# Causal attention written out unit by unit in a new order, with a rearranged first stage, on eight cores

**Profile.** The page is one execution under the profiler, slowest core; times in us unless marked ns, Lnnn a source line. Parts: engine busy times, 40 slices in busy tenths (PEclk is TensorE's granted clock), DMA queues, the critical chain, the costliest instruction groups (busy, mean ns, idle before and its releaser), DMA issues. The chain is left out here.

```text
span 274.3 us, 4823 instructions; the slowest of 8 cores (272.5 to 274.3 us)
## 1 busy us (share of the span) xinstructions
PE 250.1 (91%) x1665; PEld 188.1 (69%) x1665; DVE 174.9 (64%) x421; ACT 145.2 (53%) x272; POOL 131.6 (48%) x192
## 2 busy tenths in 40 slices
PE   1698889889999899999978999999999999799996
PEld 1544655556557568878755677789989895599894
DVE  1529573685421689999985695878858562481663
ACT  4530353536483474445633856765647556469910
POOL 9632979678941039980062278547866500000000
PEclk9999999999999999999999999999999999999999
DMA  5484131402200042300010800000000000000000
GB/s 129 153 256 102 24 131 42 153 2 79 86 3 0 0 155 76 97 0 1 2 39 20 307 1 0 1 2 0 2 2 2 0 2 0 2 0 2 1 0 19
DMA packets 6055, 13.02 MB, mean 47 GB/s; under 512 B 1808, under 2 KB 3472, under 8 KB 5904
## 3 DMA queue, kind: packets, MB, share of 16 engines
q1 hardware_dynamic: 6032, 12.72, 15.2%
HBM read 12.59 MB, written 0.13 MB: 46 GB/s over the span
## 5 line engine op out<-in xcount | busy, mean ns | idle before, releaser
L614 ACT ACTIVATE cau_pT<-ps 128x512 f32<-128x512 f32 (+1 forms) x48 | 24.4, 528 | 29.7 <-PE ps L508 29.3
L672 DVE TENSOR_REDUCE cau_negmax<-ps 128x2 f32<-128x256 f32 (+3 forms) x32 | 25.6, 821 | 12.2 <-PE ps L484 12.1
L1186 DVE CUSTOM_DVE_ANT_0 ps<-ps,rel_diag 128x512 f32<-128x512 f32 x32 | 22.3, 700 | 15.4 <-PE ps L900 14.0
L1090 ACT ACTIVATE rel_probs<-ps,rel_negmax 128x512 f32<-128x512 f32 x32 | 21.9, 689 | 11.7 <-DVE rel_negmax L1186 11.1
L1095 ACT COPY rel_pT<-ps 128x512 f32<-128x512 f32 x31 | 18.1, 583 | 11.8 <-PE ps L981 11.8
L1480 PE MATMUL ps<-h_hi,up_hi 128*128 128x512 f32 (+1 forms) x68 | 24.0, 353 | 0.0
L1868 POOL TENSOR_TENSOR up_lo<-raw,up_hi 128x512 fp32r<-128x512 f32 (+1 forms) x18 | 23.1, 1283 | 1.4
L1481 PE MATMUL ps<-h_lo,up_hi 128*128 128x512 f32 (+1 forms) x68 | 23.0, 338 | 0.0
L1482 PE MATMUL ps<-h_hi,up_lo 128*128 128x512 f32 (+1 forms) x68 | 23.0, 338 | 0.0
L981 PE MATMUL ps<-const,rel_probs 128*128 128x128 f32 x128 | 19.2, 274 | 0.1
L67 PE MATMUL ps<-idle 128*128 128x256 bf16 x124 | 17.6, 273 | 1.6 <-DVE ln_modulated L342 1.2
(11 more groups left out here) (303 smaller groups left out, 676.1 us busy)
## 6 DMA issues: line engine op xcount, KB each, us to landing
raw<-in_up SPq DMA_DIRECT2D x8, 512.0 KB, 3.8
down<-in_down SPq DMA_DIRECT2D x1, 2176.0 KB, 9.8
wqk<-in_wqk SPq DMA_DIRECT2D x2, 512.0 KB, 5.7
raw<-in_down SPq DMA_DIRECT2D x2, 512.0 KB, 3.5
wmod<-in_wmod SPq DMA_DIRECT2D x2, 384.0 KB, 5.9
const_own<-in_own SPq DMA_DIRECT2D x1, 522.0 KB, 4.1
raw<-in_pe SPq DMA_DIRECT2D x1, 512.0 KB, 3.6
raw<-in_wp SPq DMA_DIRECT2D x1, 512.0 KB, 4.2
```

Of the source, the lines that this page charges most:

```text
L614: act.activation(pT[:, (g * HG + h) % NPT, kind * T:kind * T + w], exp_bank(n)[:, 0:w], ACT.Exp).then_inc(exp_ready, 1)
L672: ve.tensor_reduce(negmax[:, i, col:col + QW + 1:QW], ps[:, first:first + 2, 0:(i + 1) * P], AX_X, ALU.max, negate=True).then_inc(max_read ...
L1090: act.activation(probs[:, n % 2, i, :], S(i), ACT.Exp, bias=negmax[:, n, i:i + 1], scale=-1.0).then_inc(exp_ready, 1)
L1186: ve.tensor_tensor_reduce(S(i), S(i), diag_of(n, i), -1.0, -NEG, ALU.add, ALU.min, negmax[:, n, i:i + 1]).then_inc(max_ready, 1)
```

**Old kernel.**

| | us |
|---|---|
| three timed runs | 276.85, 294.27, 295.23 (median 294.27) |
| profiled execution: its span on the slowest core | 274.3 |
| spans of the eight cores in it | 272.5 to 274.3 |
| PE (TensorE) busy in it | 250.1 (91%) |
| DVE (VectorE) busy | 174.9 (64%) |
| ACT (ScalarE) busy | 145.2 (53%) |
| POOL (GpSimd) busy | 131.6 (48%) |

**Reference program.**

```python
mod = (_silu(L0_c) @ L0_wmod).reshape(L0_c.shape[0], 6, 1, -1)
sa, ca, ga, sb, cb, gb = (mod[:, 0], mod[:, 1], mod[:, 2], mod[:, 3], mod[:, 4], mod[:, 5])
ga = (2 * (ga >= 0) - 1) * jnp.maximum(jnp.abs(ga), 0.25)
...
h = _layernorm(x, axis=-1) * (1 + ca) + sa          # x: 4 x 512 x 128
x = x + ga * _L0_attn_ref(h, Wq, Wk, Wv, Wo)

def _L0_attn_ref(x, Wq, Wk, Wv, Wo):                # 16 heads of 8
    scale = d ** (-0.25)
    q = (x @ Wq).reshape(b, t, h, d) * scale
    k = (x @ Wk).reshape(b, t, h, d) * scale
    v = (x @ Wv).reshape(b, t, h, d)
    dot = jnp.einsum('bqhd,bkhd->bhqk', q, k)
    causal = jnp.tril(jnp.ones((t, t), dtype=bool))
    dot = jnp.where(causal[None, None], dot, -jnp.inf)
    attn = jax.nn.softmax(dot, axis=-1)
    out = jnp.einsum('bhqk,bkhd->bqhd', attn, v).reshape(b, t, h * d)
    return out @ Wo
```

**Change tried.** In the first block, columns 0 and 1 of the modulation are finished ahead of the others, and the other four are copied aside by ScalarE and finished by VectorE at the head of the next block. The second half of the modulated features moves from ScalarE to VectorE; this is so in every layernorm that had both on ScalarE. The query weights are no longer scaled by GpSimd: the factor is given to the exponential. The rounding of three constant tiles moves from ScalarE to GpSimd and into the next block, and the table of the exponential is loaded there too. The weights of queries and keys are loaded in two parts. 23 products of idle data go ahead of the first transposes, 2 and 7 behind the later ones. In the attention the loop of periods is replaced by a written list on each engine; the queries with maxima have two buffers where they had one, and the stacked keys two where they had three. The lists of ScalarE and VectorE, cut here, follow the same units.

```diff
+        self.sil = sb("silu", 1)
+        self.sign, self.size = kept or (sb("sign", 2), sb("size", 2))
         self.silu_ready, self.made, self.step, self.ready = (nc.alloc_semaphore(f"{name}_{n}") for n in ("silu_ready", "made", "step", "ready"))
+        self.first_ready = nc.alloc_semaphore(f"{name}_first_ready")
...
+    def columns(self, pe, lo, hi):
+        for j in range(lo, hi):
+            mm = pe.matmul(self.psum[:, j:j + 1], self.wmod[:, j * D:(j + 1) * D], self.sil[:], start=True, stop=True, skip_group_check=True)
+        mm.then_inc(self.made, 1)
...
+    def multiply_in_two(self, pe):
+        pe.wait_ge(self.loaded, self.all_loaded)
+        pe.wait_ge(self.silu_ready, 1)
+        self.columns(pe, 0, 2)
+        self.columns(pe, 2, 6)
...
+    def finish_first(self, ve):
+        ve.wait_ge(self.made, 2)
+        ve.tensor_copy(self.mod[:, 0:1], self.psum[:, 0:1]).then_inc(self.first_ready, 1)
+        ve.tensor_scalar(self.mod[:, 1:2], self.psum[:, 1:2], 1.0, None, ALU.add).then_inc(self.first_ready, 1)
+
+    def keep_rest(self, act):
+        act.copy(self.mod[:, 2:6], self.psum[:, 2:6]).then_inc(self.step, 1)
+
+    def finish_rest(self, ve):
+        mod, sign, size, step = self.mod, self.sign, self.size, self.step
+        ve.wait_ge(step, 1)
+        gates = mod[:, 2::3]
...
-                act.wait_ge(scales_ready, 1)
+                act.wait_ge(*scales_ready)
             if not by_vector:
-                for c in range(2):
-                    back_ready.wait(act, c + 1)
-                    act.activation(dst[:, tokens(c)], back[c][:, 0:CH], ACT.Identity, bias=add, scale=mul)
+                back_ready.wait(act, 1)
+                act.activation(dst[:, tokens(0)], back[0][:, 0:CH], ACT.Identity, bias=add, scale=mul)
+            last.get("scalar", lambda e: None)(act)
...
-                for c in range(2):
+            if scales_ready is not None:
+                ve.wait_ge(*scales_ready)
+            for c in range(2):
+                if by_vector or c == 1:
                     back_ready.wait(ve, c + 1)
                     ve.tensor_scalar(dst[:, tokens(c)], back[c][:, 0:CH], mul, add, ALU.mult, ALU.add)
...
-        kst = [sb(f"kst{i}", [P, T], F32R) for i in range(3)]
-        qmax = sb("qmax", [P, T], F32R)
+        kst = [sb(f"kst{i}", [P, T], F32R) for i in range(2)]
+        qmax = [sb(f"qmax{i}", [P, T], F32R) for i in range(2)]
...
-            def before():
-                pe.wait_ge(start["loaded"], start["loaded_count"])
-                project_queries(0)
-                project_keys(0)
-                project_queries(1)
-                project_keys(1)
-                for s in range(NS):
-                    scores(0, s)
-                    keep_clock(pe, k, ps[:, 7, :], 3)
...
-            def body(p):
-                now, ahead, more, tail = p < NG, p + 1 < NG, p + 2 < NG, p > 0
-                if now:
-                    turn_maxima(p)
-                if ahead:
-                    scores(p + 1, 0)
-                    scores(p + 1, 1)
-                if tail:
-                    values(p - 1, 0)
-                    values(p - 1, 1)
-                else:
-                    project_values()
-                for u in range(NST):
-                    if now:
-                        key_scores(p, u)
-                    if tail:
-                        if u == 1:
-                            values(p - 1, 3)
-                            values(p - 1, 2)
-                        elif u == 4:
-                            if p == NG:
-                                turn_x()
-                            sums(p - 1)
-                            idle_products(p, 6)
-                    if ahead and u in (2, 4, 5, 6, 7, 8):
-                        scores(p + 1, (2, 4, 5, 6, 7, 8).index(u) + 2)
-                    if more and u == 3:
-                        project_queries(p + 2)
-                    if more and u == 6:
-                        project_keys(p + 2)
-                    if p == NG - 2 and u == 3:
-                        spread_gates()
-
-            periods(before, body)
...
+            pe.wait_ge(*start["qk"][0])
+            project_queries(0)
+            project_keys(0)
+            project_queries(1)
+            project_keys(1)
+            scores(0, 0)
+            scores(0, 1)
+            scores(0, 2)
+            keep_clock(pe, k, ps[:, 7, :], 3)
+            scores(0, 3)
+            keep_clock(pe, k, ps[:, 7, :], 3)
+            scores(0, 4)
+            project_values()
+            scores(0, 5)
+            scores(0, 6)
+            keep_clock(pe, k, ps[:, 7, :], 3)
+            scores(0, 7)
+            keep_clock(pe, k, ps[:, 7, :], 3)
+            keep_clock(pe, k, ps[:, 7, :], 3)
+            keep_clock(pe, k, ps[:, 7, :], 3)
+            keep_clock(pe, k, ps[:, 7, :], 3)
+            keep_clock(pe, k, ps[:, 7, :], 3)
+            turn_maxima(0)
+            scores(1, 0)
+            scores(1, 1)
+            key_scores(0, 0)
+            key_scores(0, 1)
+            project_queries(2)
+            key_scores(0, 2)
+            scores(1, 2)
+            key_scores(0, 3)
+            scores(1, 3)
+            key_scores(0, 4)
+            scores(1, 4)
+            key_scores(0, 5)
+            project_keys(2)
+            key_scores(0, 6)
+            scores(1, 5)
+            key_scores(0, 7)
+            scores(1, 6)
+            key_scores(0, 8)
+            key_scores(0, 9)
+            scores(1, 7)
+            key_scores(0, 10)
+            values(0, 0)
+            values(0, 3)
+            turn_maxima(1)
+            key_scores(0, 11)
+            values(0, 1)
+            values(0, 2)
+            scores(2, 0)
+            project_queries(3)
+            scores(2, 1)
+            key_scores(1, 0)
+            key_scores(1, 1)
...
+            key_scores(3, 0)
+            key_scores(3, 1)
+            values(2, 2)
+            key_scores(3, 2)
+            key_scores(3, 3)
+            keep_clock(pe, k, ps[:, 0, :], 6)
+            key_scores(3, 4)
+            key_scores(3, 5)
+            key_scores(3, 6)
+            key_scores(3, 7)
+            sums(2)
+            key_scores(3, 8)
+            key_scores(3, 9)
+            values(3, 0)
+            key_scores(3, 10)
+            key_scores(3, 11)
+            values(3, 1)
+            values(3, 3)
+            values(3, 2)
+            turn_x()
+            sums(3)
             join_heads()
...
-                act.activation(pT[:, (g * HG + h) % NPT, kind * T:kind * T + w], exp_bank(n)[:, 0:w], ACT.Exp).then_inc(exp_ready, 1)
+                act.activation(pT[:, (g * HG + h) % NPT, kind * T:kind * T + w], exp_bank(n)[:, 0:w], ACT.Exp, scale=SCALE).then_inc(exp_ready, 1)
...
+            load_table(act, k, ACT.Exp)
+            act.wait_ge(*start["const"])
+            round_queries(0)
+            round_keys(0)
+            round_queries(1)
+            round_keys(1)
+            exp(0, 0)
+            exp(0, 1)
+            exp(0, 2)
+            round_queries(2)
...
-                if g == 3:
+                if g == 2:
                     ve.wait_ge(scores_ready, NS)
-                wait_past(ve, k_padded, HG * (g - 2))
-                ve.scalar_tensor_tensor(out=kst[g % 3][:], in0=k_hi[:].bitcast(F32), scalar=k["neg_lo_k"], in1=key_bank(g),
+                wait_past(ve, k_padded, HG * (g - 1))
+                ve.scalar_tensor_tensor(out=kst[g % 2][:], in0=k_hi[:].bitcast(F32), scalar=k["neg_lo_k"], in1=key_bank(g),
...
-                wait_past(ve, st_ready, NST * g)
-                ve.tensor_tensor(qmax[:], qst[g % 2][:].bitcast(F32), TURNED, ALU.add).then_inc(qmax_ready, 1)
+                wait_past(ve, st_ready, NST * (g - 1))
+                ve.tensor_tensor(qmax[g % 2][:], qst[g % 2][:].bitcast(F32), TURNED, ALU.add).then_inc(qmax_ready, 1)
...
+            start["vector"](ve)
+            ve.wait_ge(*start["const"])
+            stack_queries(0)
+            stack_keys(0)
+            stack_queries(1)
+            maximum(0, 0)
+            maximum(0, 1)
+            maximum(0, 2)
+            maximum(0, 3)
+            maximum(0, 4)
+            stack_keys(1)
+            maximum(0, 5)
+            maximum(0, 6)
+            maximum(0, 7)
...
+            wqk0 = a["wqk0"].rearrange("p (m g n) -> p m g n", m=2, g=NG)
+            sp.dma_start(wqk[0][:, :, 0:2, :], wqk0[:, :, 0:2, :]).then_inc(qk_loaded[0], 16)
             sp.dma_start(const[:, P:], a["const"][:, P:]).then_inc(const_loaded, 16)
-            sp.dma_start(wqk[0][:], a["wqk0"].rearrange("p (m g n) -> p m g n", m=2, g=NG)).then_inc(attn_loaded[0], 16)
+            sp.dma_start(wqk[0][:, :, 2:, :], wqk0[:, :, 2:, :]).then_inc(qk_loaded[1], 16)
...
-        def round_constants(act):
-            act.wait_ge(x_loaded, 32)
-            act.wait_ge(const_loaded, 16)
+        def round_constants(pool):
+            pool.wait_ge(x_loaded, 32)
```

(189 more changed lines are left out.)

15 lines of the change are left out of this document (7 added, 8 removed).

**Estimate beforehand.** TensorE was taken to set the pace, through a serial prologue and then as the attention's busiest engine (45.34 of 50 us). Gains of 6 and 2.5 us summed to 8.5, counted from the lowest earlier time: 268.3 us, range 262 to 288.

**Outcome.** The kernel now needs 3.1% less time.

The changed kernel takes 268.1 us as the median of its four runs (267.56 to 269.75). The kernel before ran at two levels of time, 276 to 277 us and 294 us or more, the higher one with the cores of one die or of both at a lower clock, and every time given from here on is of the lower level. The ratio to the kernel before is 0.9694, with a 95% interval of 0.9655 to 0.9734. The profiled spans fell from 274.3 to 265.6 us.

What follows compares the result with a forecast made beforehand.

Steps and rivals of the forecast that it cites:

- 6 us from the first stage and the first maxima: Prologue up to the first turn of maxima: turn at about 22.5 us instead of 28.35, 5.5 to 6 us gained.
- 2.5 us from the attention's order: Attention: new order wins TensorE's gaps and two buffers start next-group units earlier; 2.5 us taken.
- VectorE's second stacking of queries: Before the first turn of maxima: the second query stack leaves the chain of maxima, gaining about 0.7 us.
- the new order can win only such gaps: Attention: only TensorE's idle gaps, 4.7 us of 50, can be won by the new order; 2.5 us taken.
- the attention would begin 2.4 us earlier: End of first stage: with scales shortened, the attention's first product comes near 10.5 us instead of 12.9.
- the projections at the later pace: First projections: four in a chain at the later 1.08 us pace instead of 1.91 give back about 3 us.
- 0.5 for the table of the exponential: Before the first rounding: the Exp table load of 1.28 us now sits ahead and costs about 0.5 us.
- two buffers with letting the next group start earlier: Attention: two buffers let next-group units start earlier; counted within the 2.5 us, with no size of its own.
- The rival, slower by the key padding behind GpSimd: Attention: TensorE blocked on key padding behind GpSimd's splitting, about 3 us a group, clock gain fails: 281 us; slower, chance 0.05.
- the two high times measured before: Earlier times lay between 276.85 and 295.23 us; the range's upper end allows for a measurement like the two higher ones.

**Why the total was right and its parts were not.**

The forecast was 268.3 us, 8.5 us under the fastest run before, made of 6 us from the first stage and the first maxima and 2.5 us from the attention's order. (The terms of the first part add up to 5.6 us; it was given as 5.5 to 6, and the sum used the 6.) The kernel takes 268.1 us. That the total holds is luck: two errors cancel. The profiled span fell by 8.7 us. 6.7 of them lie in the attention; 2.7 lie in the first part, counted from the start of the modulation products (20.80 us to the first turn of maxima before, 18.08 after). From these go 0.5 us for a load of the modulation's weights that came later in that execution, and 0.2 us behind the attention, where nothing had been forecast.

**The main cause is the new order of the attention.** With the new attention alone on the old first stage the kernel took 269.2 us, against about 276.6 for the kernel before; with the new first stage alone it took 275.7. The stretch from the first turn of maxima to the joining of the heads is 57.55 us before and 50.88 us after. It is 50.74 with the new attention alone and 57.59 with the new first stage alone. From the first scores to the first turn the order gave another 0.9 us (9.02 to 8.13), since VectorE's second stacking of queries (0.74 us) left that chain; 0.7 had been forecast, and this step held.

**The step that was under-sized: "the new order can win only such gaps".** The forecast took TensorE's idle time, 4.7 us of the 50 between 30 and 80 us, for the most that could be had, and half of it for what would be. In the stretch above idle time fell by 3.8 us, from 4.89 to 1.09. Before, TensorE had waited there 2.3 us for ScalarE's exponentials and 1.9 us for VectorE's maxima; after, it waits for neither. ScalarE's pauses at the first two borders between groups, 3.62 and 3.67 us, are gone too: once its exponentials have begun, its longest pause is 2.30 us. Another 2.9 us came out of TensorE's busy time, which the argument had held fixed. 1.1 us of that is the projection of the values, which now stands ahead of the first turn, where TensorE had time. The other 1.8 us was not assigned: the 64 products of the key scores were busy for 21.99 us before and 20.95 us after, but the values products for 10.06 and 10.69 us, and the ends of these records are modelled.

**The step that failed outright: the attention would begin 2.4 us earlier.** It began at 13.94 instead of 12.91 us. It was right that the old scales held the features, and they do so no longer: they are ready at 11.03 us. But the whole new block without its idle products was worth only 0.7 us: the first projection then came 4.64 us after the start of the modulation products, where it had come after 5.36 us. The transposes of the normalised tokens stand behind the modulation products, and in the trace before they ended only at 11.22 us, 0.34 us ahead of the scales; the forecast had no term for them. The nine idle products behind them then took back more than that, and the first projection came after 5.90 us.

All this ran at half rate. The first 23 idle products did bring TensorE to full rate (the four transposes of the input took 0.65 us instead of 1.11), but then it waited 1.16 us for the modulation's weights, and the granted clock read 0.51 in the next microsecond and 0.50 up to 14 us. The Trainium skill, "TensorE: Matmul & The Clock Gate", section "HAM oscillation — how this bites in real kernels", tells of bursts of products between waits for loads, each burst starting again at the lower clock. The trace agrees, with 0.51 behind that wait, though 1.16 us is far shorter than the waits of that section's example. At half rate the two idle products between the transposes held up the second half of the features, and the seven behind them ran 0.84 us past its end, to 13.64 us, and held the block. What the rate costs shows in the execution with one buffer for the queries with maxima, where the clock fell later: there the modulation products took 2.07 us instead of 2.72, and the first projection followed after 5.25 us instead of 5.90.

**The step that held in its sum: the projections at the later pace.** About 3 us were forecast, less 0.5 for the table of the exponential. From the first projection to the first scores it took 4.05 us instead of 6.42, so 2.4 us net. Both terms were too large. The pairs take 1.02 us instead of 1.91, save the first with 1.55, which gave 2.4 us and not 3; and the table, loaded from 13.90 to 15.18 us, was over before the first pair of products had ended at 15.49 us, so the price of 0.5 us was not there. The idle products that brought this pace also held the block: without any of them the first scores came 0.97 us later, counted from the modulation products, and the kernel took 268.5 us, 0.4 us more than with them, which is within the spread of the runs.

**The buffers.** The forecast credited two buffers with letting the next group start earlier. With one buffer for the queries with maxima the changed kernel took 267.5 and 268.0 us: no part of the gain.

**Which part of the order?** Putting all values products behind the turn of the maxima brought the changed kernel to 274.9 us; with the pauses filled by idle products, so that the clock stayed up, it took 272.2. So that place is worth about 4.1 us within the new order. But moving two of the four values ahead of the turn in the old loop gave 0.9988 of the time before, and with the turn and the scores moved as well it gave 1.0005, nor was there more than 0.4 us to be seen in the stretch on a core whose clock stayed up. In the latter TensorE came to wait 1.75 us for a maximum behind which stood the stacking of queries projected too late. What is shown is that the parts do not add: what costs 4.1 us when it is taken out of the new order gives nothing when it is put into the old one. Which further placement completes it was not settled, and a loop that gains what the written list does was not found.

**The rival, slower by the key padding behind GpSimd, did not come.** In the stretch with two stacked-key buffers TensorE waits for no key padding, and GpSimd's busy time there is unchanged (42.21 and 42.03 us).

The range, 262 to 288 us, was wide for the sake of the two high times measured before; 3 us either way would have held the result.

**What to carry to other kernels.**

In a pipeline over four engines, the busiest engine's idle time in a stretch does not bound what a new order gives: work can also leave the stretch for a place where that engine waits anyway, as 1.1 us did here. Test an order as a whole and part by part, because parts moved alone can merely shift the wait, as three moves in the old loop did here. Idle products helped here only where they reached up to the work they were for, and those ahead of a barrier between blocks have to end before what the other engines still do; here seven of them ran 0.84 us over. And ask of a total that comes true whether its parts did.

**What had not been expected of the hardware.**

- In the kernel before the granted clock reads 1.00 from the first microsecond, yet its first projections take 1.91 us a pair and a later one 1.08. In the changed kernel the same block reads 0.50 from 9 to 14 us, and its modulation products take the same 2.72 us. So a reading of 1.00 at the start of a run does not say that TensorE is fast; the length of a known product does.
- A fall of the clock multiplies a small pause. With all values products behind the turn of the maxima, the clock fell behind two pauses of 0.75 and 0.81 us, and 32 values products took 3.96 us; with the pauses filled by idle products they took 2.36. Filling the pauses at the three borders was worth 2.7 us of the kernel's time.
- The landing of one load of 384 KB moved the start of the modulation products between 7.15 and 9.50 us over the profiled executions, more than the 0.9 us that the new first stage gave alone. Milestones are better compared from there.
